# Feed-forward rows copied by VectorE, gathers tracked tile by tile, one transfer for both halves of x1

### Which function is being tuned?

```python
x = x + gnn(layernorm(x), src, dst, ...)
x = x + ffn(layernorm(x), w_gate, w_up, w_down)

def gnn(x, src, dst, ...):
    deg = segment_sum(ones, dst); agg = segment_sum(x[src], dst)
    h = x @ W_self + b_self + (agg / max(deg, 1)) @ W_neigh
    h = layernorm(h) * gamma + beta
    h = where(h >= 0, h, alpha * h)
    return h + x

def ffn(x, w_gate, w_up, w_down):       # weights: ternary with a scale for each 128 inputs
    return (silu(x @ gate.T) * (x @ up.T)) @ down.T
```

### What does the change do?

It does three things. VectorE does the copy of the hidden rows to the high half of hT, at the step at which ScalarE did it. A gather signals for each tile on one of nine semaphores, each shared by two tiles of a block, and TensorE waits and releases tile by tile; GpSimd also waits until the semaphore's other tile has landed. One transposing transfer moves both halves of x1, after the low half is written.

```diff
-            def turn_x1(b, part):
+            def turn_x1(b):
...
-                if part == 0:
-                    sp.wait_ge(a_hi1, b + 1)
...
-                else:
-                    sp.wait_ge(v_lo1, b + 1)
-                sp.dma_start_transpose(x1T[:, c % 2, part, :, n:n + P], halves(b)[:, part]).then_inc(ld_x1T, 16)
...
+                sp.wait_ge(a_hi1, b + 1)
+                sp.wait_ge(v_lo1, b + 1)
+                sp.dma_start_transpose(x1T[:, c % 2].rearrange("p a k n -> p (a k) n")[:, :, n:n + P],
+                                       halves(b).rearrange("p a d -> p (a d)")).then_inc(ld_x1T, 16)
...
-                    for part in range(2):
-                        if k == norm_tick(t) + 2 + 2 * part and 0 <= t - 2 < BLOCKS:
-                            turn_x1(t - 2, part)
+                    if k == norm_tick(t) + 4 and 0 <= t - 2 < BLOCKS:
+                        turn_x1(t - 2)
...
-                for load in range(LOADS):
-
-                    after(pool, p_used, (b - 1) * LOADS + load + 1 if b else 0)
-                    gather_load(idx[:, b % 2], load, gathered[load])
+                for j in range(STEPS):
+
+                    after(pool, p_used, (b - 1) * STEPS + j + 1 if b else 0)
+
+                    after(pool, gathered[j % SHARED], 16 * (2 * b + j // SHARED))
+                    gather(idx[:, b % 2], j, gathered[j % SHARED])
...
-                if j % PER_LOAD == 0:
-                    pe.wait_ge(gathered[j // PER_LOAD], (b + 1) * 16 * PER_LOAD)
+                pe.wait_ge(gathered[j % SHARED], 16 * (2 * b + j // SHARED + 1))
...
-                if j % PER_LOAD == PER_LOAD - 1:
-                    mm.then_inc(p_used, 1)
+                mm.then_inc(p_used, 1)
...
-                if s in HIGH_AT:
-                    hc, f = HIGH_AT[s]
-                    u, width = ups(hc, f), WIDTH[hc]
-                    act.wait_ge(v_h, u + 1)
...
-                    act.activation(hT[:, 0, f, 0:width], acc[:, 1, u % 2, 0:width], ACT.Copy).then_inc(a_hi, 1)
...
+                if s in HIGH_AT:
+                    hc, f = HIGH_AT[s]
+                    u, width = ups(hc, f), WIDTH[hc]
+                    dve.wait_ge(v_h, u + 1)
+
+                    if hc:
+                        dve.wait_ge(p_ff, last_use_of_hT(hc - 1, f))
+                    else:
+                        dve.wait_ge(p_sd, HELD)
+                    dve.tensor_copy(hT[:, 0, f, 0:width], acc[:, 1, u % 2, 0:width]).then_inc(v_hi, 1)
                 if s in LOW_AT:
                     lc, f = LOW_AT[s]
                     u, width = ups(lc, f), WIDTH[lc]
-                    dve.wait_ge(a_hi, u + 1)
+                    dve.wait_ge(v_hi, u + 1)
```

More of the change, by code:

```diff
@@ L23 @@
 STEPS = 18
-PER_LOAD = 2
-LOADS = STEPS // PER_LOAD
+SHARED = STEPS // 2
 TICKS = 18
@@ L417, in build @@
         st_out = [sem(f"st_out{i}") for i in range(4)]
-        gathered = [sem(f"gathered{i}") for i in range(LOADS)]
+        gathered = [sem(f"gathered{i}") for i in range(SHARED)]
         v_dl, v_hot, v_degs, v_inv, v_h0, v_chain, v_t2, v_xx, v_x1, v_n1, v_lo1, v_hsd, v_own = (
@@ L423, in build @@
             sem(n) for n in ("p_used", "p_deg", "p_sd", "p_own", "p_ff", "p_t4"))
-        a_xx, a_neg, a_x1s, a_hi1, a_scaled, a_silu, a_hi, a_dn = (
-            sem(n) for n in ("a_xx", "a_neg", "a_x1s", "a_hi1", "a_scaled", "a_silu", "a_hi", "a_dn"))
-        v_scaled, v_h, v_hlo, v_out, v_dn = (sem(n) for n in ("v_scaled", "v_h", "v_hlo", "v_out", "v_dn"))
+        a_xx, a_neg, a_x1s, a_hi1, a_scaled, a_silu, a_dn = (
+            sem(n) for n in ("a_xx", "a_neg", "a_x1s", "a_hi1", "a_scaled", "a_silu", "a_dn"))
+        v_scaled, v_h, v_hi, v_hlo, v_out, v_dn = (sem(n) for n in ("v_scaled", "v_h", "v_hi", "v_hlo", "v_out", "v_dn"))
         o_ld, o_hot, o_rows, o_used, o_agg, o_hs, o_sum, o_st, o_dl, o_inv = (
@@ L498, in load_edges @@
                 if b >= 2:
-                    sp.wait_ge(gathered[LOADS - 1], (b - 1) * 16 * PER_LOAD)
+                    for i in range(SHARED):
+                        sp.wait_ge(gathered[i], 32 * (b - 1))
                     sp.wait_ge(v_dl, b - 1)
@@ L617, in begun @@
                 return own_rows[bass.ds(at, P), :]
-            def turn_x1(b, part):
+            def turn_x1(b):
                 c = CHUNK_OF[b]
                 n = (b - FIRST[c]) * P
-                if part == 0:
-                    sp.wait_ge(a_hi1, b + 1)
[L625 to L628, removed]
-                else:
-                    sp.wait_ge(v_lo1, b + 1)
-                sp.dma_start_transpose(x1T[:, c % 2, part, :, n:n + P], halves(b)[:, part]).then_inc(ld_x1T, 16)
+                if c >= 2:
+                    sp.wait_ge(p_ff, last_use_of_x1T(c - 2))
+                elif b == 0:
+                    sp.wait_ge(p_sd, HELD_X)
+                sp.wait_ge(a_hi1, b + 1)
+                sp.wait_ge(v_lo1, b + 1)
+                sp.dma_start_transpose(x1T[:, c % 2].rearrange("p a k n -> p (a k) n")[:, :, n:n + P],
+                                       halves(b).rearrange("p a d -> p (a d)")).then_inc(ld_x1T, 16)
             def load_own(b):
@@ L637, in load_own @@
                 if b >= 4:
-                    sp.wait_ge(ld_x1T, 32 * (b - 3))
+                    sp.wait_ge(ld_x1T, 16 * (b - 3))
                 n = LAST if b == BLOCKS - 1 else P
@@ L755, in _, with gather @@
                 pool.wait_ge(st_xt[i], 16 * len(range(i, len(LATER), XTR)))
[L757 to L761, removed]
+            def gather(of, j, s):
+                pool.indirect_dma_start(
+                    out=rows[:, j, :], out_offset=None, in_=table[:, :],
+                    in_offset=bass.IndirectOffsetOnAxis(ap=of[:, j:j + 1], axis=0)).then_inc(s, 16)
             def overflow():
@@ L776, in overflow @@
                                 pool.sem_inc(pool_turn, 1)
-                                for load in range(LOADS):
-                                    gather_load(idx_o, load, o_rows)
+                                for j in range(STEPS):
+                                    gather(idx_o, j, o_rows)
                                 pool.reg_add(passes, passes, 1)
@@ L985, in step @@
                         last = FIRST[c] + SIZE[c]
-                        pe.wait_ge(ld_x1T, 32 * last)
+                        pe.wait_ge(ld_x1T, 16 * last)
                     lhs = tern[:, w, i * KT + g, :]
@@ L1291, in one_hot @@
                 dve.wait_ge(v_dl, b + 1)
-                after(dve, p_used, (b - 1) * LOADS)
+                after(dve, p_used, (b - 1) * STEPS)
                 dve.tensor_tensor(hot[:, b % 2, :, :], dstl[:, None, :].broadcast_to((P, P, STEPS)), node_j[:, :, :],
@@ L1436, in step @@
                     dve.wait_ge(a_silu, u + 1)
-                    after(dve, a_hi, u - 1)
+                    after(dve, v_hi, u - 1)
                     after(dve, v_hlo, u - 1)
@@ L1467, in norms @@
                 if first:
-                    dve.wait_ge(p_used, LOADS * (b + 1))
+                    dve.wait_ge(p_used, STEPS * (b + 1))
                     dve.wait_ge(v_inv, b + 1)
```

### Where does the old version spend its time?

One profiled execution on the slowest core, in us unless ns is written; L12 is line 12 of the kernel. 1 busy time (PEld: TensorE's weight loads), 2 busy tenths in 40 slices (PEclk: granted clock), 3 DMA queues, 4 the chain that ended last, 5 costly groups with the idle time before them and its releaser, 6 DMA issues.

```text
span 1694.9 us, 21796 instructions
## 1 busy us (share of the span) xinstructions
PE 1545.2 (91%) x6421; PEld 755.8 (45%) x6422; DVE 1053.1 (62%) x2305; ACT 1178.7 (70%) x2248; POOL 942.0 (56%) x936
## 2 busy tenths in 40 slices
PE   7999989977998999899999999989998997989897
PEld 3444444444444444444444444445444443444343
DVE  8999624555475575564665655657466566564876
ACT  5577400026686778778887786869877886878796
POOL 2123277666666666666676666667666667664000
PEclk9999999988999999999999999999999998999999
DMA  9879498987777787777777867777777878785101
GB/s 300 254 219 297 115 311 289 288 261 211 207 222 211 207 222 214 211 216 206 231 219 212 236 182 224 212 224 209 213 199 226 214 211 212 208 221 136 38 14 37
DMA packets 210883, 353.40 MB, mean 209 GB/s; under 512 B 105482, under 2 KB 105482, under 8 KB 210754
## 3 DMA queue, kind: packets, MB, share of 16 engines
q0 software_dynamic: 70560, 231.27, 48.1%
q1 hardware_dynamic: 140204, 120.73, 24.5%
HBM read 295.79 MB, written 39.62 MB: 198 GB/s over the span
## 4 chain that ended last, share of the span: by engine, by line
PE 75%; issue 9%; DVE 7%; ACT 5%; another core or an unknown queue 2%; DMA 0%; POOL 0%; DVEq 0%; ACTq 0%; POOLq 0%
PE f_ps L994 21%; PE f_ps L995 20%; PE f_ps L807 12%; PE agg_ps L889 10%; PE agg_ps L891 10%; ACT f_ps L1088 3%; PE side_ps L934 1%; DVE hsx L1265 1%; DVE hsx L1266 1%; DVE st6p L1163 1%; ACT hT L1113 0%; DVE work L1199 0%; PE agg_ps L803 0%; DVE acc L1405 0%
## 5 line engine op out<-in xcount | busy, mean ns | idle before, releaser
L759 POOL DMA_INDIRECT rows<-node_table,idx x882 | 895.6, 1015 | 458.0 <-issue 245.2
L1088 ACT ACTIVATE f_ps<-f_ps,ratio 128x512 f32<-128x512 f32 (+2 forms) x1303 | 777.6, 659 | 254.3 <-PE f_ps L995 189.4
L994 PE MATMUL f_ps<-x1T,tern 128*128 128x512 f16 (+2 forms) x1144 | 425.5, 375 | 45.7 <-ACT f_ps L1088 21.5
L995 PE MATMUL f_ps<-x1T,tern 128*128 128x512 f16 (+2 forms) x1144 | 423.7, 374 | 0.0
L889 PE MATMUL agg_ps<-rows,hot 128*128 128x512 f16 x846 | 332.8, 393 | 41.9 <-issue 41.8
L891 PE MATMUL agg_ps<-rows,hot 128*128 128x512 f16 x846 | 330.4, 391 | 1.8 <-issue 1.8
L1440 DVE SCALAR_TENSOR_TENSOR acc<-f_ps,scl,acc 128x512 f32<-128x512 f32 (+2 forms) x143 | 102.3, 716 | 253.3 <-PE f_ps L995 132.2
L994 PE MATMUL f_ps<-hT,tern 128*128 128x512 f16 (+2 forms) x572 | 213.3, 375 | 25.8 <-issue 15.1
L995 PE MATMUL f_ps<-hT,tern 128*128 128x512 f16 (+2 forms) x572 | 212.4, 374 | 0.0
L994 PEld LDWEIGHTS f_ps<-x1T,tern 128*128 128x128 f16 x1144 | 113.8, 99 | 204.1 <-ACT f_ps L1088 51.0
L889 PEld LDWEIGHTS agg_ps<-rows,hot 128*128 128x128 f16 x846 | 120.1, 142 | 160.3 <-issue 93.0
(11 more groups left out here) (176 smaller groups left out, 1702.9 us busy)
## 6 DMA issues: line engine op xcount, KB each, us to landing
rows<-node_table,idx POOLq DMA_INDIRECT x882
hsx<-own_rows SPq DMA_DIRECT2D x49, 256.0 KB
hsx<-in_x SPq DMA_DIRECT2D x48, 256.0 KB
out_nodes<-work SPq DMA_DIRECT2D x48, 256.0 KB, 2.2
xj<-xnt_rows SPq DMA_DIRECT2D x26, 256.0 KB
node_table<-work SPq DMA_DIRECT2D x25, 256.0 KB, 2.5
acc<-own_rows SPq DMA_DIRECT2D x23, 256.0 KB
own_rows<-acc SPq DMA_DIRECT2D x23, 256.0 KB
```

What stands on the lines that cost most here:

```text
L759: pool.indirect_dma_start(out=rows[:, j, :], out_offset=None, in_=table[:, :], in_offset=bass.IndirectOffsetOnAxis(ap=of[:, j:j + 1], axis ...
L994: pe.matmul(to, lhs, parts[0], start=g == 0, stop=False, skip_group_check=True)
L995: pe.matmul(to, lhs, parts[1], start=False, stop=True, skip_group_check=True).then_inc(p_ff, 1)
L1088: act.activation(ps, ps, ACT.Copy, scale=ratio[:, w if up else 2, j:j + 1]).then_inc(a_scaled, 1)
```

### How long did it take before?

| | before |
|---|---|
| median of three runs | 1693.62 us |
| profiled execution / its span | 1697.43 us / 1694.9 us |
| TensorE busy | 1545.2 us (91%) |
| ScalarE busy | 1178.7 us (70%) |
| VectorE busy | 1053.1 us (62%) |
| GpSimd busy | 942.0 us (56%) |
| mean granted TensorE clock | 0.969 |

### Did it help?

The edit cost 0.63% of the run time.

In fifteen runs each the kernel took 1705.81 us after the change (1696.66 to 1710.33) and 1694.0 us before (1688.85 to 1700.7). The ratio is 1.0063, with a 95% interval of 1.0045 to 1.0081, so about 11 us were lost. The profiled execution took 1705.49 us, with a span of 1703.7 us and a mean granted TensorE clock of 0.967 (0.969 before).

What follows compares the result with a forecast made beforehand. TensorE was taken to bound the kernel where the change acts, busy 185.0 of 200 us. The terms 13 + 1 - 3 - 1 = 10 us less gave 1683.6 us, predicted as 1684, range 1667 to 1699 us.

Steps and rivals of the forecast that it cites:

- strongest way to the other side: VectorE's copies hold back the aggregation bank's release about 0.4 us in each of 49 blocks, later transposes delay chunk starts: 1704 us.
- waiting by tile releases GpSimd earlier and gains TensorE at most 1 or 2 us: Gathers: GpSimd, already almost a whole block ahead, is released earlier by tile than by pair; counted as 1 us gained.
- the copy gives TensorE back 45% of the 28.2 us that it waited for ScalarE, 13 us: Between feed-forward products: taking 143 copies, 88.7 us, off ScalarE's queue removes 45% of TensorE's 28.2 us wait, 13 us.
- VectorE's copy costs at most 652 ns, and 3 us for standing in front of releases, and 1 us in the tail: VectorE: copies at most 93 us; 3 us charged ahead of bank releases and the aggregation bank's sum, about 1 us in tail.
- the merged transfer counts 0: x1's transpose: same bytes, high half starts two ticks later, the wait for it was 0.8 us; counted 0.

### Why was the prediction wrong?

The prediction forecast 1684 us, with a range of 1667 to 1699 us and a chance of 0.52 for a gain of over 0.5%; its strongest way to the other side was 1704 us. The kernel took 1705.81 us, 0.63% more than before.

**The main cause is that gathers and sums go tile by tile.** With that part alone the kernel was 0.58% slower (interval 0.33 to 0.83), and the whole change made it 0.63% slower. Neither of the other two parts shows a cost that is clear of its interval: VectorE's copy alone gave a ratio of 1.0014 (0.9986 to 1.0041), the merged transfer alone 0.9981 (0.9959 to 1.0003); a small cost of the copy, up to 0.41%, is not excluded. The cost stayed, at 1.0040, when each tile had a landing semaphore of its own and GpSimd no longer waited for an earlier tile, and at 1.0049 when the transfer queue waited for one landing semaphore again instead of nine. A wait for an earlier landing put on the pairs gave 0.9989, and the nine waits put on the transfer queue of the kernel before gave 0.9989. What is left is the handing over of tiles one by one between TensorE and GpSimd: TensorE's waits and signals for each tile gave 1.0016 (0.9997 to 1.0035), and with GpSimd released tile by tile as well, while landings were still told by pairs, the ratio was 1.0032 (1.0009 to 1.0054). How the cost divides between these two is not settled, as their intervals overlap.

**Step: waiting by tile releases GpSimd earlier and gains TensorE at most 1 or 2 us.** This step failed, and it is the one that made the kernel slower: forecast as 1 us gained, the part cost 0.58%, some 10 us of 1696.61. The prediction looked at which wait would be shorter, found that GpSimd runs almost a block ahead, and took the finer grain for free. The trace shows nothing gained. Counting GpSimd's stops of over 0.5 us between gathers, from the fourth block to the forty-sixth, and taking 0.30 us, the plain spacing, off each, there were 120 stops and 159.9 us before, 158.3 of it ahead of the first tile of a pair. After the change there were 124 stops and 159.4 us, 94.9 ahead of even tiles and 64.5 ahead of odd ones. The stops were spread out, not shortened.

The landing wait hardly ever held GpSimd back. In the kernel with only gathers and sums by tile, the last record of a landing came 2.71 us after the end of the gather instruction in the median, 4.42 in nine cases of ten and 8.73 at most, while the next gather on the same semaphore started 10.3 us or more after that end. Records of landings are incomplete, so these delays are lower bounds and prove nothing alone; the kernel without the wait (1.0040) and the pairs with one (0.9989) agree with them.

The page "DMA: Bandwidth & Descriptors" of the Trainium skill, section "Why a DMA increments its semaphore by 16 and not by 1", asks for one semaphore for each transfer in flight. The change comes to terms with that rule for two tiles of a block by making GpSimd wait, and no run here shows a cost of that wait.

**What stays open is the path from the hand-over to TensorE's time.** The starts of successive matmuls outside low clock stand 0.216 us apart in the median in the kernel before, after the change, and in all the kernels by tile. So no fixed price on each sum is seen in the records. TensorE's idle time lies in 50 to 70 stops of 0.6 us and more, whose sum differs from profile to profile by about as much as is to be explained (all waits named from 400 to 1560 us: 97.3 us before and 103.9 after, 108.0 with only gathers and sums by tile, 90.4 with TensorE and GpSimd by tile on shared landing semaphores). One profile of each kernel can't say which of them grew. The clock does not carry the loss in most of them: over all runs the mean granted clock was 0.974 with only gathers and sums by tile and 0.974 in the kernel before on the same chip, and on another chip 0.976 with tiles one by one but landings told by pairs, 0.977 with one wait of the transfer queue, and 0.976 in the kernel before. With a landing semaphore for each tile it was 0.974 against 0.977, so there a part may be clock.

The page "TensorE: Matmul & The Clock Gate" of the Trainium skill, section "The cost: per-tile semaphore tail", gives 26.3 ns for each signal that follows upon matmuls in array tiles. An estimate from that page for the 441 added signals is 441 x 26.3 ns = 11.6 us. The runs do not bear that out: waits and signals by tile on TensorE alone took 1.0016, which is 2.7 us of 1679.65, and by its interval at most 0.35%, which is 5.9 us; and the spacing of 0.216 us did not change.

**Step: the copy gives TensorE back 45% of the 28.2 us that it waited for ScalarE, 13 us.** This failed as well, and it carried the forecast gain. With the copy alone on VectorE ScalarE's busy time fell from 1178.7 to 1113.2 us, but the kernel was not faster (1699.28 us against 1696.61), and TensorE waited 31.3 us for the scalings in the stretch where it had waited 28.2. ScalarE's idle time before the scalings rose from 254.3 to 309.1 us on the two pages, by 54.8 of the 65.5 us that it was freed of. The queue on ScalarE was not what held these scalings back, and the trace before says so: in 24.4 of 29.0 us of such stops ScalarE had itself been idle just before the scaling, in 21.2 of them for TensorE's product, and the copy filled 0.4 us of them. An emptier queue could directly have won at best a part of the other 4.6 us. A busy share of 79% was read as a queue.

These two steps are of one size, by an estimate from the medians and ratios. The forecast was 22 us too low. For the copy it had a net gain of 9 us (13 less 3 and 1), and the copy alone took 2.4 us more (0.14%): 11 us off. For the hand-over it had a gain of 1 us, and that part lost some 10: 11 us off again.

**Step: VectorE's copy costs at most 652 ns, and 3 us for standing in front of releases, and 1 us in the tail.** The bound held, with 417 ns in the median. TensorE's waits for VectorE from 400 to 1560 us grew from 1.3 to 7.1 us with the copy alone. The tail was 2.2 us longer after the change and 3.6 with the copy alone, where it varied by 1.4 us among kernels with the copy on ScalarE, and 2.9 of the 3.6 us were TensorE's own busy time at a lower granted clock (0.95 instead of 0.97). Both charges have the sign that was forecast, in one profile each; their size is not shown.

VectorE's copy could also have slowed the gathers. This trace shows next to nothing of it: gathers that overlapped a copy took 1038 ns and the others 1017 after the change, while before it those that overlapped ScalarE's copy took 1038 and the others 1011. With the copy alone moved it was 1067 and 1014, some 6 us over the 110 gathers that overlapped, on an engine that waited 100.9 us for TensorE there between 400 and 1560 us. The page "SBUF — State Buffer" of the Trainium skill, section "Who interferes with whom", says that a copy or cast in VectorE's two-port mode locks GpSimd out while it runs; in which mode these copies ran, no run here tells.

**Step: the merged transfer counts 0.** This held: 0.9981, with an interval that just holds 1, and 1.7 us of waiting for x1T where there had been 0.8.

**The strongest way to the other side** had nearly the right time, 1704 us, by luck: it laid the loss on VectorE's copies and on late transposes, and neither shows it. Its figures do not give that time either: 0.4 us in each of 49 blocks is 19.6 us, which by itself would be 1713 us.

### What carries over to other kernels?

Where a producer runs almost a whole buffer ahead of its consumer, a finer grain of the hand-over has nothing to win and can cost: here tiles one by one instead of in pairs cost 0.58, 0.40 and 0.49% in three kernels that had it in full. Read first how far ahead the producer is, and whether its stops would get shorter or only more evenly spread. Before counting on work taken off a busy engine, look at what ended its idle time ahead of the instruction that others wait for; if that is the waiting engine itself, as in 21.2 of 29.0 us here, the two pass a result to and fro, and an emptier queue does not shorten that.

### What did the runs show that was not expected?

- Nine waits for landings instead of one on the queue that issues transfers lengthened the mean pause between x1's transposes and the load of an edge list from 1.69 us to 2.76 us in the kernel with only gathers and sums by tile, and eighteen to 3.48 us. The nine waits have no price in time: put on the kernel before they gave 0.9989.
- The kernel before took 1696.61 us on one chip and 1679.65 and 1680.67 on two others, a difference larger than any effect here. Only ratios with both kernels on the same chip could tell these parts apart.
- TensorE was granted half speed (1.2 GHz instead of 2.4) for 106.0 us of the span of the profile before and for 51.5 us of that with the nine waits alone, on another chip, which was 24.7 us shorter in its span (1694.9 and 1670.2 us). In the profile before, the matmuls behind a stop of 3.20 us at 912.96 us stood 0.43 us apart for some 3.8 us instead of 0.22. Part of what two single profiles differ by is this.
